# Layer norm's mean folded into the second weight, beta's share added to the residual

## What was changed

The second weight becomes gamma W2 minus its mean over the hidden features, so that z times it has the mean's part already taken off; `f_stat`, its transposes, its copy, `rowz` and the product with it are gone. Beta's part passes both incidence products as a constant row: what is left of it at node n is `dn[n]` times the number of n's edges, times beta W2. So the incidence step `f_H` is cut into four instructions that also count edges (`rcnt`), VectorE forms `share = dn * rcnt`, ScalarE writes share times the row beta W2 (`f_bias`, four for each graph), and GpSimd adds it to the residual `xf`. The sums over W2 are taken in the set-up by eight float32 matmuls ahead of the first graph's transposes, where four stood before the first `xw`. The load of `adj_m` waits for the whole `dn` chain, the residual addition `f_y` for `bias_added`. The order of steps is new on every engine, in the loop and, separately, in the beginning and the end. The lists of order are cut below; the loop's of GpSimd and a part of TensorE's are shown.

```diff
             def next_adjm(g):
-                sp.wait_ge(incn_made.sem, incn_made.after(g, 1))
-                sp.wait_ge(dn_read.sem, dn_read.after(g, 1))
+                sp.wait_ge(c_dn.sem, c_dn.after(g, c_dn.per))
...
+            def f_bias(g, i):
+                pool.wait_ge(xh_sum.sem, xh_sum.after(g, 2 * i + 2))
+                pool.wait_ge(bias_made.sem, bias_made.after(g, i + 1))
+                pool.tensor_tensor(xf[:, i], xf[:, i], bias[:, i % 2], ALU.add).then_inc(bias_added.sem, 1)
...
-                    (2, f_h0, 0), (2, f_h0, 1), (2, f_h0, 2), (2, f_h0, 3), (3, p_rstd, 3), (2, f_sum, 0),
-                    (2, f_sum, 1), (2, f_sum, 2), (2, f_sum, 3), (2, p_rstd, 1), (2, p_rstd, 2), (4, p_rstd, 4),
-                    (1, p_rstd, 0), (4, k_y, 0), (4, k_y, 1), (4, k_y, 2), (4, k_y, 3),
+                    (3, p_rstd, 1), (3, f_bias, 0), (3, f_bias, 1), (3, f_bias, 2), (3, f_bias, 3), (3, p_rstd, 2),
+                    (2, p_rstd, 0), (5, p_rstd, 4), (5, k_y, 0), (5, k_y, 1), (5, k_y, 2), (5, k_y, 3), (2, f_h0, 0),
+                    (2, f_h0, 1), (2, f_h0, 2), (2, f_h0, 3), (2, f_sum, 0), (2, f_sum, 1), (2, f_sum, 2),
+                    (3, p_rstd, 3), (2, f_sum, 3),
...
             def set_up_w2():
-                act.wait_ge(par_loaded, 16 * PARAM_LOADS)
                 for k in range(HT_):
-                    act.activation(w2[:, 0, k], w2_src[:, k], ACT.Copy, scale=gam_c[:, k:k + 1]).then_inc(set_act, 1)
+                    act.wait_ge(set_dve, SET_COLUMNS + k + 1)
+                    act.activation(w2[:, 0, k], w2_src[:, k], ACT.Copy).then_inc(set_act, 1)
...
+            def f_bias(g, i):
+                if i == 0:
+                    if not seen(g, 1):
+                        act.wait_ge(set_dve, SET_ROWS)
+                    act.wait_ge(c_dn.sem, c_dn.after(g, c_dn.per))
+                if i < 2:
+                    if seen(g, 1):
+                        act.wait_ge(bias_added.sem, bias_added.after(g, i + 3, ago=1))
+                else:
+                    act.wait_ge(bias_added.sem, bias_added.after(g, i - 1))
+                act.activation(bias[:, i % 2], bw_bc[:], ACT.Copy, scale=share[:, i:i + 1]).then_inc(bias_made.sem, 1)
...
             def f_relu(g, i):
-                if i == 0 and not seen(g, 1):
-                    set_up_w2()
                 act.wait_ge(conv_out.sem, conv_out.after(g, i + 1))
                 act.activation(rows[:, i], rows[:, i], ACT.Relu).then_inc(relu_made.sem, 1)
 
-            def f_stat(g):
-                act.wait_ge(stat_full.sem, stat_full.after(g, 1))
-                if seen(g, 1):
-                    act.wait_ge(xw_full.sem, xw_full.after(g, 2, ago=1))
-                copy(stat_t[0:6], bank_of(ST, 0)[0:6], stat_copied)
-
             def f_zT(g, k):
                 if k == 0:
+                    if not seen(g, 1):
+                        set_up_w2()
                     act.wait_ge(conv_full.sem, conv_full.after(g, NT))
                 act.wait_ge(zt_full.sem, zt_full.after(g, k + 1))
                 copy(uz[:].rearrange("p a n -> p (a n)")[:, k * N:(k + 1) * N], bank_of(ZT, k)[:], z_hi)
 
             def f_xw(g, k):
-                if k == 0 and not seen(g, 1):
-                    set_up_weights()
+                if k == 0:
+                    if not seen(g, 1):
+                        set_up_weights()
+                    act.wait_ge(rstd_made[Z].sem, rstd_made[Z].after(g, 1))
                 act.wait_ge(xw_full.sem, xw_full.after(g, k + 1))
                 scaled(k, bank_of(XW, k), rstd[Z], lambda t: m1[:, 0, t, 0:D], xw_hi)
 
...
-                for c, v in enumerate((gam_c, bet_c)):
-                    step(dve.tensor_copy(xp_n[:, 1, 0:24].rearrange("p (t a k) -> p a t k", a=2, k=3)[:, c],
-                                         v.unsqueeze(2).broadcast_to([P, HT_, 3])))
-                step(dve.tensor_tensor(pick[:, 1:2], ident[:, 1:2], ident[:, 4:5], ALU.add), now=True)
-                step(dve.tensor_scalar(pick[:, 0:1], pick[:, 1:2], -1.0, 1.0, ALU.mult, ALU.add))
+                for k in range(HT_):
+                    step(dve.tensor_scalar(columns(0, k), ones, gam_c[:, k:k + 1], 1.0 / DH, ALU.mult, ALU.mult))
+                for k in range(HT_):
+                    step(dve.tensor_scalar(columns(1, k), ones, bet_c[:, k:k + 1], None, ALU.mult))
...
             def set_up_w2():
+                dve.wait_ge(set_pe, 1)
+                for k in range(HT_):
+                    step(dve.scalar_tensor_tensor(w2_src[:, k], w2_src[:, k], gam_c[:, k:k + 1],
+                                                  ring_b[0][:, 0, 0:D], ALU.mult, ALU.subtract))
                 for k in range(HT_):
                     dve.wait_ge(set_act, k + 2)
-                    step(dve.scalar_tensor_tensor(w2[:, 1, k], w2_src[:, k], gam_c[:, k:k + 1],
-                                                  w2[:, 0, k].bitcast(F32), ALU.mult, ALU.subtract))
+                    step(dve.tensor_tensor(w2[:, 1, k], w2_src[:, k], w2[:, 0, k].bitcast(F32), ALU.subtract))
                 assert n_set[0] == SET_W2, n_set[0]
 
             def set_up_rows():
                 step(dve.memset(m1[:, 0, :, D:D + 2].bitcast(F32), 1.0))
                 step(dve.memset(sel[:].bitcast(F32), 0.0))
                 step(dve.memset(rowb[:].bitcast(F32), 0.0))
-                step(dve.memset(stat_t[:].bitcast(F32), 0.0))
-                step(dve.memset(rowz[:].bitcast(F32), 0.0), now=True)
+                step(dve.tensor_copy(bw_bc[:], ring_b[0][:, 0, D:2 * D]), now=True)
                 step(dve.memset(sel[0:1].bitcast(F32), 1.0))
                 step(dve.memset(sel[32:33].bitcast(F32), 1.0))
-                dve.wait_ge(set_pe, 1)
-                sums_z, hi, lo = ring_b[0][0:6, 0, 0:D], xc_s[0:6, 1, 0:D], h3[0:6, 0]
-                step(dve.tensor_copy(hi, sums_z), now=True)
-                step(dve.tensor_tensor(lo, sums_z, hi.bitcast(F32), ALU.subtract), now=True)
-                step(dve.tensor_scalar(lo, lo, pick[0:6, 1:2], None, ALU.mult), now=True)
-                step(dve.scalar_tensor_tensor(rowz[0:6], hi.bitcast(F32), pick[0:6, 0:1], lo, ALU.mult, ALU.add))
                 assert n_set[0] == SET_ROWS, n_set[0]
 
             def set_up_bias():
+                dve.wait_ge(set_pe, 2)
                 step(dve.tensor_tensor(xh_t[0:64, 0, 0:D], xh_t[0:64, 0, 0:D], xh_t[0:64, 0, D:2 * D], ALU.add), now=True)
                 step(dve.tensor_tensor(xh_t[0:64, 0, 0:D], xh_t[0:64, 0, 0:D], xh_t[0:64, 1, 0:D], ALU.add), now=True)
...
-            def f_stat(g):
-
-                cols = stat[:].rearrange("p t (a k) -> p a t k", a=2)
-                if not seen(g, 1):
-                    set_up_rows()
-                dve.wait_ge(rstd_made[Z].sem, rstd_made[Z].after(g, 1))
-                if seen(g, 1):
-                    dve.wait_ge(stat_full.sem, stat_full.after(g, 1, ago=1))
-                c_stat.begin()
-                dve.tensor_scalar(pair[:, 0], sums[Z][:, :, 0], -0.5, None, ALU.mult)
-                c_stat.link(dve.tensor_tensor(pair[:, 1], var[Z][:], rstd[Z][:], ALU.mult))
-                here(c_stat, g)
-                dve.tensor_copy(cols[:, :, :, 0], pair[:])
-                c_stat.link(dve.tensor_copy(cols[:, :, :, 1], pair[:]))
-                here(c_stat, g)
-                dve.tensor_tensor(cols[:, :, :, 2], pair[:], cols[:, :, :, 0].bitcast(F32), ALU.subtract)\
-                   .then_inc(stat_made.sem, 1)
-                c_stat.end()
-
...
-            def f_H(g):
-                dve.wait_ge(adj_loaded.sem, adj_loaded.after(g, 1))
-                if seen(g, 1):
-                    dve.wait_ge(m2_full.sem, m2_full.after(g, 2, ago=1))
-                if seen(g, 3):
-                    dve.wait_ge(o_full.sem, o_full.after(g, 2, ago=3))
-                dve.tensor_scalar(inc_n[:], adj_n[:], 0.0, None, ALU.not_equal).then_inc(incn_made.sem, 1)
+            def f_H(g, i):
+                if i == 0:
+                    dve.wait_ge(adj_loaded.sem, adj_loaded.after(g, 1))
+                    if seen(g, 1):
+                        dve.wait_ge(m2_full.sem, m2_full.after(g, 2, ago=1))
+                    if seen(g, 3):
+                        dve.wait_ge(o_full.sem, o_full.after(g, 2, ago=3))
+                dve.tensor_scalar(inc_n[:, i], adj_n[:, i], 0.0, None, ALU.not_equal, ALU.add,
+                                  accum_out=rcnt[:, i:i + 1]).then_inc(incn_made.sem, 1)
...
                 c_dn.link(dve.scalar_tensor_tensor(dn[:], dsum[:], 0.0, dmax[:], ALU.is_gt, ALU.mult))
+                here(c_dn, g)
+                dve.wait_ge(incn_made.sem, incn_made.after(g, NT))
+                c_dn.link(dve.tensor_tensor(share[:], dn[:], rcnt[:], ALU.mult))
                 c_dn.end()
...
             def f_y(g, k):
-                dve.wait_ge(xh_sum.sem, xh_sum.after(g, 2 * NT))
+                dve.wait_ge(bias_added.sem, bias_added.after(g, NT))
```

(139 more changed lines are left out.)

537 lines of the change are left out of this document (217 added, 320 removed).

## The computation

```python
def hypergraph_conv(x, adj, W, b):
    H = (adj != 0)
    w = adj.reshape(N, -1)[:, :C]                      # first row of adj
    xw = einsum('ncd,hd->nch', x, W)
    Dn = where(Dn > 0, 1 / Dn, 0), Dn = einsum('nce,ne->nc', H, w)
    Be = where(Be > 0, 1 / Be, 0), Be = H.sum(axis=1)
    m = Be[:, :, None] * einsum('nce,nch->neh', H, xw)
    return Dn[:, :, None] * einsum('nce,neh->nch', H, m) + b

z = relu(hypergraph_conv(x, adj, W1, b1))              # 512 hidden features
h = (z - mean(z)) * rsqrt(var(z) + 1e-5) * gamma + beta
y = hypergraph_conv(h, adj, W2, b2)                    # 256 features
return y + x
```

## Where the time went without the edit

| | |
|---|---|
| time, median of 3 runs | 1506.4 us (1505.81 to 1507.53) |
| the profiled execution's own time | 1506.9 us |
| its span in the trace | 1505.0 us |
| TensorE matmul busy | 1439.3 us (96%) |
| TensorE weight load busy (overlaps) | 1070.8 us (71%) |
| VectorE busy | 1220.2 us (81%) |
| ScalarE busy | 909.1 us (60%) |
| GpSimd busy | 294.6 us (20%) |
| mean granted TensorE clock | 0.991 |

### Its profile

The page is one execution under the profiler, slowest core; times in us unless marked ns, Lnnn a source line. Parts: engine busy times, 40 slices in busy tenths (PEclk is TensorE's granted clock), DMA queues, the critical chain, the costliest instruction groups (busy, mean ns, idle before and its releaser), DMA issues.

```text
span 1505.0 us, 27502 instructions
## 1 busy us (share of the span) xinstructions
PE 1439.3 (96%) x9926; PEld 1070.8 (71%) x9926; DVE 1220.2 (81%) x2832; ACT 909.1 (60%) x1597; POOL 294.6 (20%) x344
## 2 busy tenths in 40 slices
PE   7888999999999999999999999999999999999887
PEld 6677677767777677777767777776777777677544
DVE  6586988979798897979889797888979788796854
ACT  3345567575665756566575656657565665756654
POOL 3211022222112222211222121122212212220110
PEclk8999999999999999999999999999999999999999
DMA  8020121211213122121311122131112213112020
GB/s 271 0 85 22 57 78 57 91 58 62 86 57 120 57 73 73 56 91 56 118 56 70 57 75 91 56 118 56 70 49 84 91 56 119 56 57 70 2 84 15
DMA packets 67016, 108.96 MB, mean 72 GB/s; under 512 B 4560, under 2 KB 23568, under 8 KB 66960
## 3 DMA queue, kind: packets, MB, share of 16 engines
q1 hardware_dynamic: 66960, 108.22, 21.9%
HBM read 99.82 MB, written 8.39 MB: 72 GB/s over the span
## 4 chain that ended last, share of the span: by engine, by line
PE 59%; issue 18%; DVE 13%; ACT 5%; POOL 2%; DMA 1%; ACTq 0%; POOLq 0%; DVEq 0%; SPq 0%
PE ring_f L1426 31%; PE ring_b L1426 10%; PE ring_b L1708 5%; PE pv_acc L1724 5%; DVE bns L995 3%; PE ring_f L1626 2%; DVE rows L1118 2%; DVE att L1253 2%; POOL rstd L527 2%; PE ring_f L1628 2%; PE ring_f L1627 2%; ACT hf L607 2%; DVE uz L1038 1%; DMA adj_n<-in_adj 1%; ACT uz L597 1%
## 5 line engine op out<-in xcount | busy, mean ns | idle before, releaser
L1253 DVE TENSOR_TENSOR att<-ring_b,at 128x1024 f32<-128x1024 f32 x256 | 305.7, 1217 | 44.4 <-PE ring_b L1708 42.4
L759 ACT ACTIVATE att<-att 128x1024 f32<-128x1024 f32 x256 | 257.6, 1052 | 29.1 <-DVE att L1253 27.5
L527 POOL TENSOR_TENSOR rstd<-var,mhalf 128x4 f32<-128x4 f32 x80 | 82.4, 1068 | 723.1 <-DVE var L1010 723.1
L1426 PE MATMUL ring_f<-w,uz 128*128 128x256 f32 (+1 forms) x896 | 189.2, 333 | 1.1 <-DVE uz L1038 0.6
L1426 PEld LDWEIGHTS ring_f<-w,uz 128*128 128x128 f32 x896 | 150.9, 191 | 22.0 <-DVE uz L1038 6.3
L1724 PE MATMUL pv_acc<-att,xp_n 128*32 128x512 f32 x1024 | 139.0, 615 | 4.4 <-ACT att L759 3.5
L1708 PE MATMUL ring_b<-xc_t,xp_s 32*128 32x512 f32 x1536 | 130.2, 429 | 6.8 <-DVE att L1253 6.8
L1426 PEld LDWEIGHTS ring_f<-m,inc_n 128*128 128x128 f32 x1024 | 124.3, 190 | 15.6 <-issue 13.1
L1426 PE MATMUL ring_f<-m,inc_n 128*128 128x256 f32 x1024 | 130.4, 285 | 3.3 <-DVE m L1043 2.1
L1708 PEld LDWEIGHTS ring_b<-xc_t,xp_s 32*128 32x128 f32 x1536 | 67.1, 185 | 92.7 <-issue 51.6
L597 ACT ACTIVATE uz<-ring_f 128x512 fp32r<-128x512 f32 x128 | 71.2, 596 | 73.5 <-PE ring_f L1426 41.6
(11 more groups left out here) (200 smaller groups left out, 3219.1 us busy)
## 6 DMA issues: line engine op xcount, KB each, us to landing
at<-in_adjT SPq DMA_DIRECT2D x32, 1024.0 KB, 6.0
rows<-in_adjT SPq DMA_DIRECT2D x16, 1024.0 KB, 5.3
adj_n<-in_adj SPq DMA_DIRECT2D x16, 1024.0 KB, 5.5
adj_n<-in_adjT SPq DMA_DIRECT2D x16, 1024.0 KB, 5.3
x_in<-in_x SPq DMA_DIRECT2D x16, 512.0 KB, 3.9
out_x<-h SPq DMA_DIRECT2D x15, 512.0 KB, 6.9
wrow<-in_adj SPq DMA_DIRECT2D x16, 256.0 KB, 6.1
att<-in_Wk SPq DMA_DIRECT2D x3, 256.0 KB, 4.4
```

Of the source, the lines that this page charges most:

```text
L527: pool.tensor_tensor(rstd[k][:], var[k][:], mhalf[:], ALU.pow).then_inc(rstd_made[k].sem, 1)
L759: act.activation(v, v, ACT.Tanh).then_inc(tanh_made.sem, 1)
L1253: dve.tensor_tensor(att[:, u % 2, 2 * half:2 * half + 2], ring_b[half][:], at[:, u % NT].unsqueeze(1).broadcast_to([P, 2, N]), ALU.mult).t ...
L1426: ins = pe.matmul(dst, lhsT, rhs, start=(first and n == 0), stop=(last and n == len(pairs) - 1), skip_group_check=True)
```

## Measured

Run time went down by 1.0%.

The changed kernel takes 1492.7 us (median of 6 runs, 1488.5 to 1494.3) against 1507.4 us before (6 runs): a ratio of 0.9897, 95% interval 0.9881 to 0.9914. It is faster by 1.0%, some 15 us; forecast were 31 us, and the time lies above the stated range. The profiled execution took 1493.0 us, with a span of 1491.3 us.

A forecast was written before the change was run, and what follows sets the result against it. The prediction took TensorE to bound the loop. From 1506.4 us it subtracted 30.7 for the removal, added 5 for the set-up and subtracted 6 for the new orders: about 1475 us, between 1461 and 1488.

The forecast's parts named there:

- The bound: In the loop, TensorE was busy 92.87 of 94 us and stays the bound; VectorE was at 80.69.
- The turn of 92 us: Loop turn assumed after the change, in which VectorE would be busy for some 82 us.
- The price of the removal: On TensorE, 64 statistics products (19.6 us, plus 1.5 idle) and 64 transposes (9.6 us) gone: 30.7 us saved.
- VectorE's counting hidden because TensorE has more work: In the loop, VectorE's added counting costs no time, since VectorE at some 82 us leaves TensorE the bound.
- The size for VectorE: Four counting instructions of 679 ns replace one of 1224 ns: some 1.5 us more per graph, partly paid back.
- GpSimd's additions hidden: Four additions of 755 ns, 3.0 us per graph, run during TensorE's second convolution and cost nothing.
- The rival at 1523 us: GpSimd's four additions exposed ahead of the residual addition in all 16 graphs: 48 us more; slower given 0.03.
- The set-up: Serial set-up, eight float32 products instead of four and W2 through VectorE before ScalarE: 5 us more.
- The new orders: New orders of beginning and end recover some of TensorE's 18.3 us idle in the first 94: 6 us gain.

## Review

### Why the prediction was wrong

The direction was right, the size was not: forecast were 1475 us, between 1461 and 1488, and measured were 1492.7. The main cause is one term. The work taken off TensorE was priced at 30.7 us and is worth 14.7: with the statistics alone taken out of the kernel before, and every order kept, it ran in 1492.0 us against 1506.7, a ratio of 0.9899 where the whole change has 0.9897.

- **The bound, right.** TensorE was to stay the bound of the loop. After the change it is busy for 92.10 us of a window of 94, and VectorE for 83.19. The turn of 92 us that the prediction used was the span divided by 16 graphs, less the saving; a turn of the loop measures 88.4 us before and 88.0 after.
- **The price of the removal, the step that failed.** The prediction took 19.6 us for 64 products and 9.6 us for 64 transposes from the groups' busy times, and added 1.5 us of idle time. These times count the whole length of each matmul, 0.28 us, while the next starts 0.12 us after it. The same stretches of TensorE's timeline, with and without the statistics, differ by 0.45 us for the products and 0.44 us for the transposes, 0.89 us for each graph and 14.2 for 16, and the engine's own busy time fell by 13.3 us. The trace of before could have warned of the direction: the busy times of TensorE's groups add up to 1808 us and the engine's own is 1439.3. It would not have given the size: 29.2 us scaled down by that ratio are still 23.2.
- **VectorE's counting hidden because TensorE has more work: the argument failed, the outcome held.** The prediction took the counting as hidden because VectorE was busy for less of a turn than TensorE. With the change in the orders of before the kernel took 1514.3 us, 22.4 more than with the removal alone. One incidence instruction without counts in place of four with counts brought it down to 1497.3: the counting costs 17.0 us in that place. It lies between two gates of the tanh attention (VectorE's products ahead of the tanh) and makes 2.42 us of 1.14, and TensorE, which needs the tanh, waits 0.94 us in the turn looked at. TensorE's waits for the tanh are 12.6 us less in all without the counts (15.9 to 3.3); the other 4.4 us were not traced. VectorE is busy for only 79.83 us of a window of 94 in that kernel, and still holds TensorE up, since its order puts the new work ahead of something awaited. In the new orders the counts cost nothing that can be measured: without them the changed kernel took 1491.3 us. The size for VectorE, 1.5 us more for each graph or 24 in all, less what the dropped statistics pay back, was too low: its busy time rose by 50.3 us. Some 16 are the work that came and went, and most of the rest is unchanged work that takes longer in the new orders.
- **GpSimd's additions hidden, right.** The rival at 1523 us, four additions exposed ahead of the residual addition, did not come: without the counts and the four additions the changed kernel takes 1492.9 us, as long as with them. In one turn the last addition ends at 734.5 us (733.73 + 0.74) and the residual addition starts at 738.29, as GpSimd's timeline after shows:

```profile
733.73 0.74 POOL L543 TENSOR_TENSOR xf<-xf,bias 128x256 f32<-128x256 f32 x1 [1.28 <-ACT bias L646]
```

and VectorE's:

```profile
738.29 1.77 DVE L1146 SCALAR_TENSOR_TENSOR xf<-ring_f,dn,xf 128x256 f32<-128x256 f32 x4
```

- **The set-up, put at 5 us more, too dear.** In the old orders the first graph's second convolution begins at 50.46 us with the change and at 50.99 with the removal alone, so nothing is added by then, though the counting takes 1.28 us of it (without the counts it begins at 49.18). The eight products of the sums take 3.61 us, where the four took 3.58.
- **The new orders, put at a gain of 6 us, too little, and for another reason.** They were counted as a gain of the beginning and the end. They are worth 21.6 us (1514.3 less 1492.7), and all of it pays for the additions: without counts and share they leave the kernel at 1492.9 us. A turn is then 88.0 us, against 87.6 in the old orders with nothing added, so the new loop is not faster by itself. Which of its places costs the 0.4 us was not tried.

So the sum, measured: 14.7 us for the removal, less 22.4 for the additions in the old orders, plus 21.6 for the new orders, is 13.9 us. The prediction had 30.7, less 5, plus 6. Additions and orders cancel in both; the missing 16 us are the price of the removal. That they cancel in the measured sum too is luck as far as the prediction goes: it put the counting and the additions at nothing, and the orders, which pay for them, at 6 us that no row priced.

### What to carry to other kernels

A pipelined matmul is priced by the distance between starts, best by the same stretch of two timelines, and not by its record or by the busy time of its group; where the groups add up to more than the engine's own busy time, the excess is overlap. Before work is called hidden on an engine that is not the bound, find the instruction that stands behind it in that engine's order and ask who waits for it. A change that comes with new orders should also be run in the old ones: here a gain of 14.7 us had become a loss of 8 until the orders took it back.

### What the runs showed of the hardware

Asked for a count, VectorE's comparison takes about twice as long for each column. One instruction of 2048 columns without counts held the engine for 1.14 us, 0.28 us for each 512, and each counting instruction of 512 columns for 0.60 us, the accumulator's read within that. The cut into four explains little of it, by an estimate from two other forms: VectorE's two-operand instructions hold it for 0.60 us with 512 columns (`tr_l`, two in the 1.20 us from 690.99 to 692.19) and for 1.14 us with 1024 (`att`, 694.61 to 695.75), which leaves 0.06 us for each instruction. The Trainium skill, "SBUF — State Buffer", section Who interferes with whom, says that `tensor_scalar` can enter the modes that use a second port, but not in the form that also writes out its accumulator; these spacings agree with it.

Twice the float32 products in the set-up cost no more time (3.61 us against 3.58), at twice the granted clock. The four of before ran, from 37.75 us on, almost wholly at a granted clock of 0.50, the 1.2 GHz level: in the stretch from 32 to 38 us TensorE was busy for only 2.49 us, and the clock fell in it, to 0.72 on the mean. The eight of the changed kernel, right behind the first convolution, ran at 1.00, the 2.4 GHz level. The windows of before:

```profile
32.00:38.00 6.00, 2.49 (x14) 1.77 (x15) 5.93 (x17) 2.34 (x5) 0.04 (x1) 0.72 0.31 102
38.00:41.30 3.30, 3.30 (x9) 0.82 (x7) 2.68 (x9) 0.46 (x1) 0.98 (x1) 0.50 0.00 0
```

The window of after:

```profile
32.50:36.50 4.00, 4.00 (x21) 3.45 (x21) 3.23 (x7) 1.30 (x3) 0.00 (x0) 1.00 0.00 0
```
